# Softmax of a ViT layer: exponential before or after the transpose of the scores

## The edit

The exponential moves behind the transpose. Shifted scores are transposed, in two halves of 4 heads that have semaphores of their own, and ScalarE takes the exponential of each half as it reads PSUM and writes it to SBUF; the exponential in place and the copy are gone. In ScalarE's order the halves stand at 9, 12, 16, 18, 24, 26, 30, 34; the exponentials stood at 8, 12, 16, 18, 24, 25, 30, 34 and the copies at 9, 15, 20, 21, 26, 28, 32, 36. The transposes keep their places, and all other stages theirs.

```diff
-    "turn_probs": [16, 19, 24, 27, 32, 35, 39, 42],
+    "turn_scores": [16, 16, 19, 19, 24, 24, 27, 27, 32, 32, 35, 35, 39, 39, 42, 42],
...
-    "exponentials": [8, 12, 16, 18, 24, 25, 30, 34],
-    "probs_out": [9, 15, 20, 21, 26, 28, 32, 36],
+    "exponentials": [9, 9, 12, 12, 16, 16, 18, 18, 24, 24, 26, 26, 30, 30, 34, 34],
...
-            def turn_probs(t):
-                pe.wait_ge(S["exp_done"], t + 1)
+            def turn_scores(n):
+
+                t, half = n // 2, n % 2
+                pe.wait_ge(S["shifted"], t + 1)
                 if t > 0:
-                    pe.wait_ge(S["probT_ready"], t)
-                for hd in range(HEADS):
+                    pe.wait_ge(S[f"exp_{half}"], t)
+                for hd in range(half * HEADS // 2, (half + 1) * HEADS // 2):
                     ins = turn(turned_ps[:, hd], prob[:, t % 2, 2 * hd:2 * hd + 2].rearrange("p s n -> p (s n)"))
-                ins.then_inc(S["probT_done"], 1)
+                ins.then_inc(S[f"turned_{half}"], 1)
 
             def attend(t):
-                pe.wait_ge(S["probT_ready"], t + 1)
+                pe.wait_ge(S["exp_0"], t + 1)
+                pe.wait_ge(S["exp_1"], t + 1)
...
-            def exponentials(t):
-                act.wait_ge(S["shifted"], t + 1)
-                nc.scalar.activation(prob[:, t % 2], prob[:, t % 2], ACT.Exp).then_inc(S["exp_done"], 1)
-
-            def probs_out(t):
-                act.wait_ge(S["probT_done"], t + 1)
+            def exponentials(n):
+                t, half = n // 2, n % 2
+                act.wait_ge(S[f"turned_{half}"], t + 1)
                 if t >= 2:
                     act.wait_ge(S["o_done"], t - 1)
-                nc.scalar.activation(probT[:, t % 2], turned_ps[:], ACT.Copy).then_inc(S["probT_ready"], 1)
+                heads = slice(half * HEADS // 2, (half + 1) * HEADS // 2)
+                nc.scalar.activation(probT[:, t % 2, heads], turned_ps[:, heads], ACT.Exp)\
+                  .then_inc(S[f"exp_{half}"], 1)
...
                 if t >= 2:
-                    dve.wait_ge(S["probT_done"], t - 1)
+                    dve.wait_ge(S["turned_0"], t - 1)
+                    dve.wait_ge(S["turned_1"], t - 1)
```

More of the change, by code:

```diff
@@ L272, in vit_layer @@
         names = ("tok_done h0_ready xin_ready xc_ready xcT_done xnT_ready qk_done kT_ready qT_ready "
-                 "v_done vdiag_ready s_done shifted exp_done probT_done probT_ready o_done o_read attn_ready "
+                 "v_done vdiag_ready s_done shifted turned_0 turned_1 exp_0 exp_1 o_done o_read attn_ready "
                  "squared rms_ready aT_done aT_ready wo_done h_ready hsum_ready zc_ready zcT_done zT_ready w1_done gelu_ready "
@@ L301, in deal_banks @@
                     used += [-1] * 4
-                    last += [(S["shifted"], TILES)] * 2 + [(S["probT_ready"], TILES)] * 2
+                    last += [(S["shifted"], TILES)] * 2 + [(S["exp_0"], TILES), (S["exp_1"], TILES)]
                 if name not in RING_USES or (name == "expert_down" and n % TG):
@@ L505, in next_layer @@
                 ins.then_inc(S["next_done"], 1)
-            return (tokens, turn_input, project_qk, project_v, scores, turn_probs, attend, turn_attn, attn_out,
+            return (tokens, turn_input, project_qk, project_v, scores, turn_scores, attend, turn_attn, attn_out,
                     turn_mlp, mlp_up, fold_sums, mlp_down, turn_ffn, ffn_tokens, expert_up,
@@ L762, in last_gelu @@
                   .then_inc(S["ngelu_ready"], 1)
-            for stage, n in in_order((lam_exps, input_affine, qk_out, values, exponentials, probs_out, attn_square,
+            for stage, n in in_order((lam_exps, input_affine, qk_out, values, exponentials, attn_square,
                                       attn_affine, mlp_affine, mlp_gelu, hidden_square, ffn_affine, ffn_tokens_out, expert_gelu,
```

## The computation

```python
scores = jnp.einsum('bhnd,bhmd->bhnm', q, k)          # 16 maps, hd = 8
attn = jax.nn.softmax(scores, axis=-1)
attn = attn.reshape(B, HEADS, 2, N, N)
attn = attn[:, :, 0] - lam * attn[:, :, 1]
out = jnp.einsum('bhnm,bhmd->bhnd', attn, v)
out = rmsnorm(out, subln_w) * (1.0 - LAMBDA_INIT)
out = out.transpose(0, 2, 1, 3).reshape(B, N, D)
return out @ Wo.T
```

## Where the time went without the edit

| | |
|---|---|
| time, median of 3 | 127.24 us |
| profiled execution, span | 126.1 us |
| TensorE busy | 99.2 us (79%) |
| VectorE busy | 87.8 us (70%) |
| ScalarE busy | 58.8 us (47%) |
| GpSimd busy | 58.9 us (47%) |
| chain that ended last, by engine | DVE 43%, PE 34%, issue 7%, ACT 5% |
| one tile's scores, transposes, product with the values on TensorE | 1.09, 1.09, 1.13 us |
| maxima, shift of one tile on VectorE | 1.22, 1.23 us |

### Its profile

One profiled execution on the slowest core, in us unless ns is written; L12 is line 12 of the kernel. 1 busy time (PEld: TensorE's weight loads), 2 busy tenths in 40 slices (PEclk: granted clock), 3 DMA queues, 4 the chain that ended last, 5 costly groups with the idle time before them and its releaser, 6 DMA issues.

```text
span 126.1 us, 2509 instructions
## 1 busy us (share of the span) xinstructions
PE 99.2 (79%) x908; PEld 81.4 (65%) x908; DVE 87.8 (70%) x268; ACT 58.8 (47%) x124; POOL 58.9 (47%) x70
## 2 busy tenths in 40 slices
PE   0599599935998896986938479975959889999990
PEld 0589399523466465546727367764849789979980
DVE  0004635699638899999999999898999999940031
ACT  4000120453336493773656365970917425557811
POOL 7992394991000009993495874486222527300000
PEclk9999999999599999999999955999999999999999
DMA  3889930001100010000001998910000000002002
GB/s 102 230 280 358 402 132 19 16 17 25 26 16 5 19 25 5 0 0 0 5 0 40 280 374 277 382 35 0 0 0 0 5 0 0 0 5 83 0 0 83
DMA packets 8860, 10.24 MB, mean 81 GB/s; under 512 B 3472, under 2 KB 4752, under 8 KB 8848
## 3 DMA queue, kind: packets, MB, share of 16 engines
q1 hardware_dynamic: 8848, 10.08, 24.6%
HBM read 9.03 MB, written 0.52 MB: 76 GB/s over the span
## 4 chain that ended last, share of the span: by engine, by line
DVE 43%; PE 34%; issue 7%; ACT 5%; DMA 4%; POOL 4%; SPq 1%; DVEq 0%; ACTq 0%
DVE cent L805 6%; PE ring L340 5%; DVE prob L811 5%; DVE negmax L863 5%; PE ring L491 4%; DVE x_sb L927 4%; DVE stats L785 4%; DMA x_sb<-xT 4%; POOL rstd L571 4%; DVE onorm L877 2%; PE turned_banks L482 2%; DVE mv L788 2%; PE turned_banks L316 2%; PE score_banks L378 2%; DVE x_sb L811 2%
## 5 line engine op out<-in xcount | busy, mean ns | idle before, releaser
L571 POOL TENSOR_TENSOR rstd<-var,exponent 128x2 f32<-128x2 f32 (+2 forms) x28 | 29.7, 1064 | 48.4 <-DVE var L888 22.7
L340 PE MATMUL ring<-tokw,x_sb 128*128 128x128 f32 x96 | 14.0, 315 | 4.8 <-DMA x_sb<-xT 4.8
L340 PEld LDWEIGHTS ring<-tokw,x_sb 128*128 128x128 f32 x96 | 13.6, 228 | 5.1 <-issue 5.1
L805 DVE TENSOR_SCALAR cent<-h,mv,rstd 128x128 f32<-128x128 f32 x24 | 10.7, 620 | 4.7 <-POOL rstd L571 4.6
L705 ACT ACTIVATE probT<-turned_banks 128x1024 f32<-128x1024 f32 x8 | 8.2, 1019 | 9.2 <-PE turned_banks L316 9.2
L400 PEld LDWEIGHTS value_bank<-vdiag,probT 128*64 128x64 f32 x256 | 8.2, 138 | 6.0 <-ACT probT L705 5.5
L400 PE MATMUL value_bank<-vdiag,probT 128*64 128x34 f32 x256 | 9.0, 225 | 3.3 <-ACT probT L705 3.3
L378 PE MATMUL score_banks<-kdiag,qT 64*64 64x512 f32 x64 | 9.6, 673 | 1.7 <-DVE prob L811 1.7
L863 DVE TENSOR_REDUCE negmax<-score_banks 128x16 f32<-128x1024 f32 x8 | 9.7, 1215 | 1.2 <-PE score_banks L378 1.2
L811 DVE TENSOR_TENSOR h<-ring,row_sb 128x256 f32<-128x256 f32 x4 | 1.7, 419 | 12.2 <-PE ring L340 12.2
L811 DVE TENSOR_TENSOR prob<-score_banks,negmax 128x1024 f32<-128x1024 f32 x8 | 9.8, 1224 | 0.3
(11 more groups left out here) (155 smaller groups left out, 220.9 us busy)
## 6 DMA issues: line engine op xcount, KB each, us to landing
x_sb<-xT SPq DMA_DIRECT2D x12, 256.0 KB, 6.6
fc<-fc1T SPq DMA_DIRECT2D x8, 256.0 KB, 4.4
fc<-fc2T SPq DMA_DIRECT2D x8, 256.0 KB, 5.8
kdiag<-kT SPq DMA_DIRECT2D x32, 16.0 KB, 1.8
out<-x_sb SPq DMA_DIRECT2D x4, 128.0 KB, 1.7
tokw<-tok_wT SPq DMA_DIRECT2D x3, 128.0 KB, 3.1
row_sb<-rows SPq DMA_DIRECT2D x1, 272.0 KB, 6.6
qkvo<-qkvoT SPq DMA_DIRECT2D x1, 256.0 KB, 5.8
```

The costliest lines, as they stand in the source:

```text
L340: ins = mm(dst[:, t * P:(t + 1) * P], x_sb[:, g, c, t * P:(t + 1) * P], tokw[:, c], start=(c == 0 and t == 0), stop=(c == KC - 1), skip_gr ...
L571: nc.gpsimd.tensor_tensor(rstd[:, k, g, at:at + n], var[:, k, g, at:at + n], exponent[:, 0:n], ALU.pow).then_inc(s_rstd[k], 1)
L805: ins = nc.vector.tensor_scalar(dst[:, t], src[:, t], mv[:, k, g, t, 0:1], rstd[:, norm, g, second * TG + t:second * TG + t + 1], ALU.subt ...
```

## On the chip

New time over old: 1.0438, so slower.

| | before | after |
|---|---|---|
| time, median of 4 | 127.10 us | 133.06 us |
| ratio, 95% interval | | 1.0438 [1.0354, 1.0521] |
| profiled execution, span | 126.1 us | 130.6 us |
| ScalarE busy | 58.8 us | 51.7 us |
| mean granted clock of TensorE, 41.5 to 70 us | 1.00 | 0.80 |

What follows compares the result with a forecast made beforehand. VectorE was taken to bound the kernel once attention runs (busy 26.91 of 28.50 us). Waits of 2.4 and 0.7 us, less 0.4 at the start, plus 0.4 for the clock, gave 130.3 us, range 128.0 to 132.8.

Steps and rivals of the forecast that it cites:

- the direction: Whole kernel: slower, by about 2.7 us before the clock; chance 0.62 of slower by over 2%.
- The first wait: VectorE, for the square of tile 1 behind tile 3's exponentials: stalls about 2.6 us, 2.4 more than before.
- The second wait: Group 1's eviction behind tile 7's exponentials: output projection and VectorE's moments come about 0.7 us later.
- The gain at the start: VectorE's 2.49 us wait for the lambda exponential: pipelined halves end about 0.4 us sooner, a gain of 0.4.
- ScalarE's other 7 us of saved work: ScalarE loses about 0.9 us a tile, but is idle half the time; hardly any is on the path.
- the clock's term: TensorE idles about 4 us at the first stall; a lower granted clock may cost 0 to 1.5 us, 0.4 added.
- The sum: Whole kernel: 2.4 + 0.7 - 0.4, about 2.7 us, plus 0.4 for the clock; predicted time 130.3 us.
- VectorE's waits in attention before the change: Waits before VectorE's work between 41.5 and 70 us add up to about 1 us.
- The rival that the waits would be filled: TensorE reaches tile 3's transposes sooner, the start gains more: about 126.4 us; no chance of its own given.

## Review

### Why the prediction had the direction and the waits right, and the clock too small

**The cause of the loss** is the order of ScalarE's stages. The exponential had needed only the shifted scores; behind the transpose it needs TensorE too, but the exponentials of tiles 3 and 7 kept places ahead of two calls that VectorE waits for: the square of tile 1, and the eviction of turned attention for group 1. With these two calls put ahead and nothing else changed, the kernel took 127.42 us, 0.999 of the kernel before, where the change took 133.06 us (1.0438). With the two calls moved back in the kernel before, its exponential and copy untouched, it took 136.51 us (1.0654).

**The first wait**, VectorE's for the square of tile 1, was forecast as 2.6 us in place of 0.22, from scores 1.1, product with the values 1.1, half the transposes 0.55, two exponentials 1.2 and the square 0.3. It measured 2.52 us, and 2.52 us again in both runs that kept the order and filled TensorE's idle time. In these traces ScalarE ran its calls in the program's order: the square ran at 47.21 us, right behind the exponentials, though its input was written by 44.62 us. The Trainium skill states the rule (TensorE: Matmul & The Clock Gate, "Architectural detail: the array is 16× 32×32, not 1× 128×128"): the queues of ScalarE and VectorE are strictly first in, first out. The trace agrees, with the square at 47.21 us.

**The second wait**, VectorE's for group 1's output projection, was forecast as 0.7 us. With the same order and the clock held at 1.00 it was 0.65 us, but in the changed kernel it was 2.52 us, since the transposes of tile 7 (1.97 us for 1.09) and group 1's projection (1.22 for 0.61) ran at half the clock, and the product of tile 6 ahead of them (1.67 for 1.13) in part. Putting only the square ahead left the kernel at 130.76 us (1.0221), 2.3% above the kernel with both calls ahead. That is as much as the first place by the ratios, but uncertain by about 1%; the traces show 1.4 us (1.1%) more wait at this place (2.25 against 0.83 us).

**The gain at the start** was forecast as 0.4 us on VectorE's wait for the lambda exponential. That wait went from 2.49 to 1.55 us, but part of this is the clock at the start, which differs between executions. Among executions whose preceding wait, for tile 1's scores, is nearly the same, the old form shows 2.49 (after 1.17) and 1.94 (after 0.96), the new 2.29 and 2.23 (after 1.16 and 1.17) and 1.56 (after 0.94): 0.2 to 0.4 us. So 0.4 was a fair size, and ScalarE's other 7 us of saved work were off the path, as said.

**The step that failed is the size of the clock's term.** TensorE's idle time was forecast to bring a lower clock that costs 0 to 1.5 us, and 0.4 us went into the sum. TensorE's idle stretch came as forecast (3.85 us for about 4), and the clock fell to 0.50 behind it. But it fell a second time at about 69 us (0.50 from 69 to 75 us), on just the work that the second wait hangs on, and that was not foreseen. With TensorE's idle time filled by transposes that nobody reads, the changed order took 128.78 us (1.0150): the filling gave back 1.0438 - 1.0150, 2.9% or 3.7 us, and that is what the clock's term measured. The Trainium skill has this in TensorE: Matmul & The Clock Gate, "What's actually happening": "the default state is throttled, and activity releases the throttle." The traces agree: 0.50 from 50 to 58 us behind the idle stretch, 1.00 in the same window with the stretch filled.

**What the order costs** splits in about two halves. With the idle time filled likewise and the two calls put ahead the kernel took 125.84 us (0.9931), so the order costs 2.8 us with the clock held up, against 5.7 us without the filling (1.0438 - 0.999 of 127 us). About half of this is the waits themselves, and half the lower clock that comes with them; each figure is uncertain by about 1.2 us.

**The sum** was 2.4 + 0.7 - 0.4 + 0.4, which gave 130.3 us. The same split of the measured 4.4% is 2.8 us for the two waits (3.1 forecast), 3.7 for the clock (0.4 forecast), and -0.9 for the rest (-0.4 forecast for the start), together 5.6 us. On the 127.24 us of before that is 132.8 us, the upper end of the range, and the median of 133.06 us lies just above it. The prediction also put VectorE's waits in attention before the change at about 1 us; the trace lists 0.65 us (0.43 and 0.22), which enters no term. The rival that the waits would be filled did not occur, since TensorE's own order kept scores 4 (at 43.46 us) and the product of tile 2 (44.48) ahead of tile 3's transposes (45.54).

**Why the form alone gives so little.** With the two calls put ahead the kernel is at 0.999 of the kernel before, and at 0.9931 once TensorE is kept busy. VectorE bounds attention (26.85 of 28.5 us busy in the latter), so a shorter path on ScalarE and TensorE mostly lets TensorE wait in longer pieces for VectorE (1.70 us before tile 5's scores with the two calls ahead). There the clock fell as well, to 0.63 from 50 to 58 us, and the filling that held it at 1.00 is worth 0.6% (0.999 to 0.9931). Whether the 0.7% below the kernel before is then the form's alone is not shown: the kernel before was not run with the filling, and its own clock was 0.50 from 72 to 78 us, where the filled kernel had 0.72.

**Open:** why the clock falls in one place or execution and not in another. Ahead of the second fall TensorE idled 2.09 us, up to 68.18 us; the kernel before idled the same 2.09 us at the same place, up to 66.01 us, and kept 1.00 to 71 us. So what brings the second fall about is not shown. With only the long stretch filled, one execution took 128.26 us at a mean clock of 0.960, one 130.96 at 0.915, and two 133 us at 0.909.

### What to carry to other kernels

When an operation in a statically ordered engine moves behind another engine's work, look at every later call in its queue: what it now waits for, they wait for. Walk the order of all engines from the new dependency to the next call that the bounding engine needs; two such calls made the kernel here 4.4% slower, and moving two numbers took it back. Price the idle time that this leaves on TensorE as well: here the lower clock cost about as much again as the waits.

### What the runs showed of the hardware

The granted clock fell behind idle stretches that I had taken for too short to matter. With the two calls put ahead, TensorE idled 0.23, 1.70 and 0.75 us between 42 and 50 us and then ran at half the clock: the product with the values took 1.93 us where it takes 1.13. The kernel before idled 0.62, 1.23 and 0.31 us in a like stretch, and kept 1.00. The length of one stretch does not decide it either: behind 2.09 us without a matmul, at the same place in the program, the kernel before kept 1.00 (64 to 71 us), while the changed kernel and the one with the two calls ahead fell (0.50 from 69 to 75 us, 0.57 from 66 to 70 us). With the two calls ahead, 37 transposes of the identity (4.8 us in all), put in the idle stretches, held the clock at 1.00 from 41.5 to 70 us, and VectorE's waits for TensorE in that stretch were gone.
